# Scores thinned out in the first output step and thickened later, in a two-layer cross-attention kernel

## What was changed

The first output step takes units of scores in slots 13 and 15 alone (before: 1, 5, 7, 10 and 13), and later ones in 1, 5, 7, 9, 13 and 15. The last four query slots take none. In the first output step the splits of operands 0 and 1 of the next step stand in slots 12 and 14 instead of 5 and 9. Upper parts of `wo4` go to slots 0 and 1 (before 1 and 3), those of `wo6` to 8 and 9 (before 7 and 8), and the first lower half of `wo3` one slot ahead.

```diff
             elif w < QUERY_SLOTS:
-                take = w % 3 == 0
+                take = w % 3 == 0 and w < QUERY_SLOTS - 4
             else:
-                take = i in (1, 5, 7, 10, 13) and (i > 9 or pair not in log_steps)
+
+                take = i in (1, 5, 7, 9, 13, 15) and (i > 9 or 0 < pair and pair not in log_steps)
...
-        for m, halves in enumerate(((-24, -23), (-11, -10), (-7, -6), (-3, -2), (1, 3), (4, 5), (7, 8))):
+        for m, halves in enumerate(((-24, -23), (-11, -10), (-7, -6), (-3, -2), (0, 1), (4, 5), (8, 9))):
             for half, w in enumerate(halves):
                 WO_UPPER.setdefault(QUERY_SLOTS + w, []).append((m, half))
         WO_LOWER = {}
-        for m, halves in enumerate(((-18, -17), (-8, -7), (-4, -3), (-1, -1), (6, 7), (8, 9), (10, 11))):
+        for m, halves in enumerate(((-18, -17), (-8, -7), (-4, -3), (-2, -1), (6, 7), (8, 9), (10, 11))):
...
                 if -1 <= pair < PAIRS - 1:
-                    if i == 5:
+
+                    if i == (5 if pair else 12):
                         split_op(pair + 1, 0)
-                    if i == 9:
+                    if i == (9 if pair else 14):
                         split_op(pair + 1, 1)
```

## The computation

```python
# layer 0, per batch (32 batches of 128 x 1024): channel attention, then a norm of the whole block
q = Wq @ y + bq;  k = Wk @ y + bk;  v = Wv @ x + bv
attn = softmax(q_h k_h^T / sqrt(128))              # 8 heads of 16 x 16
o = Wo @ (attn @ v) + bo + x
h = (o - mean(o)) * rsqrt(var(o) + eps) * gn_w + gn_b
# layer 1: attention over 128 positions, 32 query heads of width 32, 8 key/value heads
q = lora_linear(h, Wq, Aq, Bq);  k, v = lora_linear(y, ...)
p = softmax(q k^T / sqrt(32))
out = h + lora_linear(p @ v, Wo, Ao, Bo)           # x @ W + 2 * (x @ A @ B)
```

## The kernel as it stood

| what | value |
|---|---|
| time, median of 3 runs | 1350.2 us (1349.46 to 1350.23) |
| the profiled execution's own time | 1352.2 us |
| its span | 1350.4 us |
| TensorE matmul busy | 1326.5 us, 98% |
| VectorE busy | 929.8 us, 69% |
| ScalarE busy | 827.7 us, 61% |
| TensorE in the chain of work that ended last | 94% |
| first product of an output step starts | 880.66 us |

### Profiler output for the unedited kernel

One profiled execution on the slowest core, in us unless ns is written; L12 is line 12 of the kernel. 1 busy time (PEld: TensorE's weight loads), 2 busy tenths in 40 slices (PEclk: granted clock), 3 DMA queues, 4 the chain that ended last, 5 costly groups with the idle time before them and its releaser, 6 DMA issues.

```text
span 1350.4 us, 23739 instructions
## 1 busy us (share of the span) xinstructions
PE 1326.5 (98%) x7135; PEld 1051.9 (78%) x7135; DVE 929.8 (69%) x2075; ACT 827.7 (61%) x2931; POOL 160.7 (12%) x129
## 2 busy tenths in 40 slices
PE   6999999999999999999999999999999999999999
PEld 4778888888888888888888888766767676766666
DVE  5666666666665777777777776586776777666666
ACT  4566666555550777777757776766566666665441
POOL 6533333222210000000000001400000000000000
PEclk9999999999999999999999999999999999999999
DMA  6455556667756888788777888989998999988872
GB/s 186 149 187 196 195 193 197 223 222 223 233 177 195 247 236 232 216 234 231 229 212 218 236 230 266 278 243 246 262 247 235 256 249 254 252 235 230 235 226 87
DMA packets 194817, 300.42 MB, mean 222 GB/s; under 512 B 26562, under 2 KB 93732, under 8 KB 194180
## 3 DMA queue, kind: packets, MB, share of 16 engines
q1 hardware_dynamic: 194692, 298.90, 76.6%
HBM read 213.88 MB, written 84.93 MB: 221 GB/s over the span
## 4 chain that ended last, share of the span: by engine, by line
PE 94%; DVE 2%; DMA 1%; ACT 1%; SPq 1%; issue 1%; DVEq 0%; ACTq 0%
PE bank L669 25%; PE bank L711 23%; PE bank L562 13%; PE bank L730 7%; PE bank L763 5%; PE bank L774 5%; PE bank L622 3%; PE bank L544 2%; PE bank L507 2%; PE bank L640 2%; PE bank L587 1%; PE bank L655 1%; PE bank L592 1%; PE bank L524 1%; PE bank L604 1%
## 5 line engine op out<-in xcount | busy, mean ns | idle before, releaser
L981 ACT ACTIVATE bank<-bank,negs 128x128 f32<-128x128 f32 x1024 | 347.2, 339 | 188.1 <-DVE negs L1236 187.7
L669 PE MATMUL bank<-hT,wq 128*128 128x512 f32 x1488 | 390.4, 400 | 0.0
L711 PE MATMUL bank<-wo,op 128*128 128x512 f32 x1344 | 345.7, 394 | 1.2 <-issue 1.2
L669 PEld LDWEIGHTS bank<-hT,wq 128*128 128x128 f32 x1488 | 263.9, 189 | 46.1
L711 PEld LDWEIGHTS bank<-wo,op 128*128 128x128 f32 x1344 | 249.0, 188 | 53.0 <-issue 2.4
L1231 DVE TENSOR_REDUCE maxes<-bank 128x4 f32<-128x512 f32 x256 | 175.5, 685 | 117.3 <-PE bank L730 116.9
L998 ACT ACTIVATE probT<-bank 128x512 f32<-128x512 f32 x256 | 151.2, 602 | 103.9 <-PE bank L763 101.4
L981 ACT ACTIVATION_READ_ACCUMULATOR bank<-bank,negs 128x1 f32 x1024 | 208.4, 204 | 0.0
L562 PE MATMUL bank<-wkv_hi,yT 128*128 128x512 f32 x512 | 201.5, 421 | 0.0
L730 PEld LDWEIGHTS bank<-k_stack,q_stack 96*128 96x128 f32 x1024 | 150.4, 191 | 16.3 <-issue 0.6
L730 PE MATMUL bank<-k_stack,q_stack 96*128 96x128 f32 x1024 | 147.3, 266 | 0.4 <-DMA q_stack<-q_dram 0.4
(11 more groups left out here) (167 smaller groups left out, 1634.6 us busy)
## 6 DMA issues: line engine op xcount, KB each, us to landing
q_stack<-q_dram SPq DMA_DIRECT2D x256, 256.0 KB, 4.0
q_dram<-q_part SPq DMA_DIRECT2D x64, 512.0 KB, 4.2
q_stack<-q_dram SPq DMA_DIRECT2D x256, 128.0 KB, 4.3
y_in<-in_ctx SPq DMA_DIRECT2D x32, 512.0 KB, 4.4
x_in<-in_x SPq DMA_DIRECT2D x32, 512.0 KB, 5.2
h_dram<-h_out SPq DMA_DIRECT2D x32, 512.0 KB, 2.6
h_in<-h_dram SPq DMA_DIRECT2D x32, 512.0 KB, 3.7
k_stack<-k_dram SPq DMA_DIRECT2D x128, 128.0 KB, 3.4
```

The lines of the kernel that those rows point to most:

```text
L669: m = pe.matmul(bank(u % 2).rearrange("p (a n) -> p a n", a=2), wq[:, block, part, c, :], hT[(group + 1) % 2][:, :, of, c, :], start=c == ...
L711: mm = pe.matmul(out_bank(pair, m), op[m][:, of, c, :], wo[m][w][:, c, :], start=c == 0 and of == 0 and w == 0, stop=c == GROUP - 1 and of ...
L981: act.activation(part, part, ACT.Exp, bias=negs[:, n % RING, j:j + 1], scale=SCORE1, accum_out=sums[:, score_column(k), g, j:j + 1]).then_ ...
```

## Timing with the edit

Run time stayed within half a per cent, down by 0.32%.

The changed kernel took 1347.37 us (median of ten runs, 1345.32 to 1349.07), the kernel before 1351.97 us in the ten runs beside it (1349.46 to 1353.66). The ratio is 0.9968, with a 95% interval of 0.9957 to 0.9978: 4.3 us less, between 3.0 and 5.8 (the two medians alone differ by 4.6 us).

What follows compares the result with a forecast made beforehand. The prediction took TensorE to bound the kernel, with only its idle time to win: first-step waits of 3.36 us, of which it expected about 3.0 us to go, giving 1347.2 us, between 1346.0 and 1350.3.

Steps and rivals of the forecast that it cites:

- TensorE sets the end, and only its idle time can be won: Steady output step: TensorE busy 30.30 of 30.30 us; unit count stays 256, so its own work does not shrink.
- All four waits of the first step should go, 3.36 us in all: First output step: TensorE waits 0.63, 0.52, 1.02 us for probabilities and 1.19 us called issue; up to 3.4 us won.
- The sum, 3.0 us: Whole kernel: about 3.0 us won of up to 3.4, since some wait may stay as TensorE moves forward.
- Both engines come free earlier, and the probabilities queue behind the exponents: First output step: ScalarE stood 3.22 us for VectorE's maxima, probabilities behind those exponents; the change frees both engines earlier.
- The moved roundings of `wo4`: First output step: two roundings of wo4 moved ahead, counted among what frees both engines; no size of their own.
- A sixth unit fits on ScalarE, and no wait comes of it: Later output steps: a unit adds at most 2.17 us to ScalarE's 18.89; 21.1 us fits into 30 us.
- The way to the other side: Exponents delay probabilities: 0.6 us wait in eight steps, 4.8 us against 3.4 won, 1351.6 us; slower given 0.07.

## Afterwards

### Why the prediction was right, and where its sizes were off

The main cause: in the first output step VectorE's in-order queue ran late (it was busy 15.38 of the 17.00 us from 885 to 902), ScalarE stood in order behind it, and TensorE waited for both. The change took work out of these queues ahead of the things that TensorE waited for. The first step went from 34.34 to 29.71 us. About 1.5 us of that are TensorE's own work on three units of scores fewer, most of which comes back later; the other 3.1 us were stalls. With the placement of scores alone the step took 30.67 us, with the moves of splits and weight parts alone 32.54 us.

- **TensorE sets the end, and only its idle time can be won.** The first half was right: later steps of six units took 30.56 us against 30.24 of five, with TensorE busy throughout. The second half was not: the number of units stays the same, but their cost depends on the slot. A unit costs TensorE 0.45 us in most slots and 0.60 in slot 10, which the change empties. The first step has 1.5 us less of such work and the last query slots 0.85 us, and the 15 later steps together gave back only 1.58 us, so some 0.8 us of work went. The prediction had put this at nothing.
- **All four waits of the first step should go, 3.36 us in all.** Three went; the wait for the lower part of `wo4` stayed with 0.67 us. Putting the two splits back to slots 5 and 9 made that wait 1.51 us and the step 0.83 us longer, so this wait hangs on VectorE's queue. In the changed kernel VectorE itself stood 0.79 us for a transfer of query parts and then worked without a wait up to `wo4`; that the transfer holds the rest of the wait is read from the trace and wasn't tried.
- **The sum, 3.0 us.** It was low. The measured ratio of 0.9968 is 4.3 us (3.0 to 5.8), and the traces account for 3.9 us: 4.63 in the first step and 0.85 for two units fewer in the query slots, less 1.58 in later steps. (For the 0.85: those slots took 469.06 us before, with one wait of 0.39, and 467.82 us without any wait in the changed kernel with its weight parts put back. The changed kernel's own trace had 470.07 us there, with three waits of 1.68 us on transfers or issue in all.) Two terms were off. One is the 0.8 us of work above. The other is that the profile's idle times count from a modelled end of the product before, and understate the stall: the step took 34.34 us where one with the same five units took 30.24, that is 4.10 us of stall against 3.36. The two products below show it in single: 889.34 - 887.15 = 2.19 us before, 886.65 - 885.26 = 1.39 us after, so 0.80 us were lost where the profile says 0.63. Of the 4.10 us some 1.0 stayed, so the 3.1 us won lie near the 3.0 expected because two errors met: a stall read too small, and less of it left standing than there was. That the predicted time of 1347.2 us lies so near to the measured 1347.37 is luck: the kernel before had a median of 1351.97 us in ten runs and of 1350.2 in the three that the prediction started from.
- **Both engines come free earlier, and the probabilities queue behind the exponents.** The order was right, but the exponents' own work was not what cost: with the exponents of the step's five units cut to 0.17 us each, the step stayed at 34.26 us, since ScalarE stood 3.28 us for VectorE's maxima and 1.03 and 1.47 us for its splits. With four additions on VectorE narrowed (about 2 us less), the step took 32.64 us: the wait on `wo4` and one of the three on probabilities went.
- **The moved roundings of `wo4`.** The prediction counted them among what frees the engines, and that is so for one wait. The wait of `context` (1.02 us before) stands behind two roundings on ScalarE; it stayed with 0.93 us when only the scores were moved, and it came back with 0.93 us when the roundings of `wo4` and `wo6` and the lower part of `wo3` were put back to their old slots in the changed kernel. But there the wait on `wo4` went in turn, and the step was 29.98 us, 0.27 longer.
- **A sixth unit fits on ScalarE, and no wait comes of it.** Right: it added 1.18 us to ScalarE's work in a steady step (18.89 to 20.07 us), where the prediction allowed at most 2.17. The way to the other side, 0.6 us of wait in each six-unit step, didn't come. These steps show no wait; after the first step the changed kernel's TensorE waited 0.6 us for probabilities, in two places, as much as before.

A product ahead of the first wait and the product that waited, in TensorE's timeline of the kernel before and of the changed one (start, length; the waiting one of before started at 889.34):

```profile
887.15 1.55 PE L711 MATMUL bank<-wo,op 128*128 128x512 f32 x6
```

```profile
885.26 1.55 PE L712 MATMUL bank<-wo,op 128*128 128x512 f32 x6
886.65 0.39 PE L764 MATMUL bank<-q_stack,k_stack 98*128 98x512 f32 x1
```

How ScalarE could stand idle with work at hand is a matter of order. In the kernel before, the second-pass product of slot 1 started at 884.11 us, and its probabilities ran at 888.68 us, behind exponents that could not start before 887.29 us, while ScalarE idled for 3.22 us. The Trainium skill, in PSUM — Partial Sum Buffer, section Engine vs sequencer instructions, says that the queues of ScalarE and VectorE are strictly first in, first out; this trace agrees.

What stays open: how much of the gain comes from the last query slots and how much from the first step's own slots, since no run moved the units of one without the other. VectorE's late start belongs in the main to the former: before, it stood 1.89 us for the products of a unit in the last query slots and came to the first step's work 1.73 us behind the first output product; with that unit gone it came 0.03 us ahead of it, and with the old weight parts put back as well it still did (0.04 us ahead).

### What to carry to other kernels

When the bounding engine waits for engine X, look at what X itself stood for. Three of the four waits were put down to ScalarE, but cutting 1.3 us per unit from its exponents brought 0.1 us. Cutting 2 us from VectorE, for which ScalarE stood, brought 1.7 us, of which 1.2 are the wait that was VectorE's own from the start and 0.5 one of ScalarE's three. And look at each wait by itself: one of the three did hang on ScalarE's own work, two roundings that stood ahead.

Read a stall from the length of a whole step beside a step without stalls, or from starts of instructions, rather than from the idle times that the profile gives: here 4.10 us against 3.36. In the same way read the cost of an item from the length of its slot, with and without it.

When two placements each take out stalls, their gains overlap (2.2 and 1.8 us alone, 3.1 together), so each is to be judged with the other in place as well as alone: the weight parts were worth 0.27 us beside the other two.

### What the runs showed of the hardware

The length of a stretch whose bounding engine isn't interrupted repeats to 0.06 us between traces: steady steps of five units took 30.22 to 30.28 us in four kernels. What varies are stretches with DMA waits. The query slots took 469.06 to 469.57 us in four kernels with eight units in their last slots, and 467.82, 468.32, 469.36 and 470.07 us in four kernels with six; the last is the changed kernel with the two waits of 0.83 and 0.63 us. With the bracketed waits taken off, the first four had 468.7 to 468.9 us and the others 467.8 to 468.4. The stretch ahead of them varied by 2.6 us with the same code. So ten runs told whole times apart to about 1.5 us, while one trace shows the length of an undisturbed step to 0.06 us. How well the stalled first step repeats isn't shown, since each kernel has one trace.

In the kernel before, TensorE's granted clock was 0.83 from 20 to 30 us and 0.88 from 50 to 60 us of the span (between the two levels, 1.2 and 2.4 GHz), in the changed kernel 1.00 in both. In the ten us ahead of each of these stretches TensorE was busy 7.80 and 8.00 us before, 8.16 and 7.97 us in the changed kernel. Traces with such dips had their first query product anywhere from 409.1 to 411.7 us, the two without at 409.1 and 409.2, so the dips alone don't tell the difference of 2.4 us between the two traces of the comparison.
